# Five chunks of 256, 384, 512, 512 and 384 tokens in place of four of 512

### What is the reference?

```python
# selective scan over 2048 tokens, 512 channels, 16 states for each channel
u    = silu(conv1d_causal_4taps(h @ in_proj_u) + conv_b)
dt   = softplus(dt_proj(u @ x_proj[:128]) + dt_b);  B, C = u @ x_proj[128:]
state = exp(dt * A) * state + (dt * u) * B       # token after token
y    = (sum over states of state * C + D * u) * silu(h @ in_proj_gate)
x    = x + ga * (y @ out_proj)
# mixture of experts: all 64 experts are computed for every token, weighted by W
W    = softmax(top8(h2 @ router))
out  = sum over e of (silu(h2 @ gate_e) * (h2 @ up_e) * W[:, e]) @ down_e + shared expert
x    = x + gb * out
```

### Which lines change?

The chunk sizes become a list, and the number of chunks is its length. Buffers keep 512 columns; every operation, transfer and broadcast takes as many columns (or tiles of 128 tokens) as its chunk has. There are six passes where there were five. The core of the diff:

```diff
-    T = 512
-    CH = L // T
+    SIZES = [256, 384, 512, 512, 384]
+    T = max(SIZES)
+    CH = len(SIZES)
...
+        def start_of(c):
+
+            return sum(SIZES[:c])
+
+        def tiles_of(c):
+
+            return SIZES[c] // P
+
+        def groups_of(c):
+
+            return [range(t, min(t + 2, tiles_of(c))) for t in range(0, tiles_of(c), 2)]
...
-                    nc.gpsimd.tensor_tensor(prod[:, r, e, :], states[:, hf, d, :], c_repl[:, hf, :],
+                    nc.gpsimd.tensor_tensor(prod[:, r, e, 0:SIZES[p]], states[:, hf, d, 0:SIZES[p]],
+                                            c_repl[:, hf, 0:SIZES[p]],
...
-                        nc.gpsimd.tensor_tensor(y[:, d, :], y[:, d, :], prod[:, r, e, :],
+                        nc.gpsimd.tensor_tensor(y[:, d, 0:SIZES[p]], y[:, d, 0:SIZES[p]], prod[:, r, e, 0:SIZES[p]],
...
-                v.tensor_tensor(d_bu[:, r], dtu[:, 2 * r:2 * r + 2, :],
-                                b_row.to_broadcast([P, 2, T]), ALU.mult) \
+                v.tensor_tensor(d_bu[:, r, :, 0:SIZES[p]], dtu[:, 2 * r:2 * r + 2, 0:SIZES[p]],
+                                b_row.to_broadcast([P, 2, SIZES[p]]), ALU.mult) \
...
-                v.tensor_tensor_scan(states[:, hf, d, :], da_bank(p, i, c, e)[:], d_input[:, e, :],
+                v.tensor_tensor_scan(states[:, hf, d, 0:SIZES[p]], da_bank(p, i, c, e)[:, 0:SIZES[p]],
+                                     d_input[:, e, 0:SIZES[p]],
...
-                    last = mm(gate_ps[q][:], w_gu[:, s, k * 2 * P:k * 2 * P + P], h_moe[:, k, :],
+                    last = mm(gate_ps[q][:, 0:SIZES[m]], w_gu[:, s, k * 2 * P:k * 2 * P + P], h_moe[:, k, 0:SIZES[m]],
...
-                    last = mm(out_ps[k][:], w_down[rows, s, k * P:(k + 1) * P], inter[rows, s % 2, :],
+                    last = mm(out_ps[k][:, 0:SIZES[m]], w_down[rows, s, k * P:(k + 1) * P], inter[rows, s % 2, 0:SIZES[m]],
...
-                    nc.scalar.activation(c_th[:], c_th[:], ACT.Exp)
+                    nc.scalar.activation(gb_tmp[:], c_th[:], ACT.Exp)
```

More of the change, by code:

```diff
@@ L62, in adaln_mamba_moe @@
     GU = KH * 2 * P
+    assert sum(SIZES) == L and all(size % P == 0 and size > P for size in SIZES)
     assert N == HALVES * BODIES and PAIRS == QUARTERS + 1 and DB == 4 and KH == 2 and R == P \
@@ L157, in adaln_mamba_moe, with groups_until @@
         b_ps_first = bank[5]
+        def start_of(c):
[4 more added lines that the diff above has]
+            return [range(t, min(t + 2, tiles_of(c))) for t in range(0, tiles_of(c), 2)]
+        def groups_until(c):
+            return sum(len(groups_of(e)) for e in range(c))
         def b_in_psum(p, i):
@@ L544, in _, with modulate @@
             sca.wait_ge(dve_setup, 1)
-            def modulate(dst, ps, cj, sj, k, done):
-                nc.scalar.activation(dst[:, k, :], ps[:], ACT.Identity, bias=col(sj, k), scale=col(cj, k)) \
+            def modulate(c, dst, ps, cj, sj, k, done):
+                nc.scalar.activation(dst[:, k, 0:SIZES[c]], ps[:, 0:SIZES[c]], ACT.Identity, bias=col(sj, k), scale=col(cj, k)) \
                     .then_inc(done, 1)
@@ L620, in start_y @@
                 for b in range(DB):
-                    last = nc.scalar.activation(y[:, b, :], u[:, b, :], ACT.Copy, scale=d_sk[:, b:b + 1])
+                    last = nc.scalar.activation(y[:, b, 0:SIZES[p]], u[:, b, 0:SIZES[p]], ACT.Copy, scale=d_sk[:, b:b + 1])
                 last.then_inc(y_started, 1)
@@ L644, in pair_tanh @@
                 rows = rows_of(j)
-                nc.scalar.activation(act[rows, q, :], gate_ps[q][rows, :], ACT.Tanh, scale=0.5).then_inc(th_ready, 1)
+                nc.scalar.activation(act[rows, q, 0:SIZES[m]], gate_ps[q][rows, 0:SIZES[m]], ACT.Tanh, scale=0.5).then_inc(th_ready, 1)
             def outputs(m):
@@ L656, in router @@
                     sca.wait_ge(negmax_ready, p + 1)
-                    for t in range(TT):
+                    for t in range(tiles_of(p)):
                         nc.scalar.activation(e_val[:, t, :], logits[:, t, 0:E], ACT.Exp,
                                              bias=neg_max[:, t:t + 1])
-                    nc.scalar.activation(sh_th, logits[:, :, E:E + 1], ACT.Tanh, scale=0.5) \
+                    nc.scalar.activation(sh_th[:, 0:tiles_of(p), :], logits[:, 0:tiles_of(p), E:E + 1], ACT.Tanh, scale=0.5) \
                         .then_inc(e_val_ready, 1)
@@ L808, in _, with norm_stats @@
             post_step, post_sync = steps(dve_post, 0)
-            def norm_stats(step, sync, src, first):
-                for t in range(TT):
+            def norm_stats(step, sync, src, first, tiles):
+                for t in range(tiles):
                     step(v.bn_stats(stats[:, first + t, :], src[:, t, :]))
                 sync()
-                for t in range(TT):
+                for t in range(tiles):
                     step(v.bn_aggr(mean_var[:, first + t, :], stats[:, first + t, :]))
@@ L837, in norm_root, with norm_apply @@
                     sync()
-            def norm_apply(dst, src, first, ready):
-                for t in range(TT):
+            def norm_apply(dst, src, first, tiles, ready):
+                for t in range(tiles):
                     last = v.tensor_scalar(dst[:, t, :], src[:, t, :], mean_var[:, first + t, 0:1],
@@ L978, in pair_gate @@
                 rows = rows_of(j)
-                v.scalar_tensor_tensor(act[rows, q, :], act[rows, q, :], 1.0, gate_ps[q][rows, :], ALU.add, ALU.mult) \
+                v.scalar_tensor_tensor(act[rows, q, 0:SIZES[m]], act[rows, q, 0:SIZES[m]], 1.0,
+                                       gate_ps[q][rows, 0:SIZES[m]], ALU.add, ALU.mult) \
                     .then_inc(act_ready, 1)
@@ L997, in pair_weigh @@
                 rows = rows_of(j)
-                v.tensor_tensor(inter[rows, q, :], gate_ps[q][rows, :], w_rep[rows, s, :], ALU.mult).then_inc(inter_ready, 1)
+                v.tensor_tensor(inter[rows, q, 0:SIZES[m]], gate_ps[q][rows, 0:SIZES[m]], w_rep[rows, s, 0:SIZES[m]],
+                                ALU.mult).then_inc(inter_ready, 1)
             def finish(m):
                 x = x_mid[m % 2]
-                for k in range(TT // 2):
-                    dve.wait_ge(oT_ready, m * (TT // 2) + k + 1)
-                    v.tensor_tensor(x[:, 2 * k:2 * k + 2, :], x[:, 2 * k:2 * k + 2, :],
-                                    out_t_ps[k][:].rearrange("p (t h) -> p t h", h=H), ALU.add) \
+                for k, group in enumerate(groups_of(m)):
+                    tiles = slice(group.start, group.stop)
+                    dve.wait_ge(oT_ready, groups_until(m) + k + 1)
+                    v.tensor_tensor(x[:, tiles, :], x[:, tiles, :],
+                                    out_t_ps[k][:].rearrange("p (t h) -> p t h", h=H)[:, 0:len(group), :], ALU.add) \
                         .then_inc(out_ready, 1)
@@ L1030, in residual @@
                     dve.wait_ge(stored, (p - 1) * 16 + FREE)
-                for k in range(TT // 2):
-                    tiles = slice(2 * k, 2 * k + 2)
-                    dve.wait_ge(attn_ready, p * (TT // 2) + k + 1)
-                    v.tensor_tensor(x[:, tiles, :], bank[6 + k][:].rearrange("p (t h) -> p t h", h=H),
+                for k, group in enumerate(groups_of(p)):
+                    tiles = slice(group.start, group.stop)
+                    dve.wait_ge(attn_ready, groups_until(p) + k + 1)
+                    v.tensor_tensor(x[:, tiles, :],
+                                    bank[6 + k][:].rearrange("p (t h) -> p t h", h=H)[:, 0:len(group), :],
@@ L1286, in pre_piece @@
                     pe.wait_ge(xn_ready, c + 1)
-                    for t in range(TT):
+                    for t in range(tiles_of(c)):
                         last = nc.tensor.transpose(piece_bank(index)[:, t * P:(t + 1) * P],
@@ L1295, in pre_piece @@
                             pe.wait_ge(conv_in, 16 * 3)
-                        in_proj_piece(first + KH + b, b)
+                        in_proj_piece(c, first + KH + b, b)
                     if c == 1 and k == conv_slots(c, b)[2]:
@@ L1384, in out_transposes @@
                 pe.wait_ge(ofm_ready, (m + 1) * KH)
-                for t in range(TT):
+                for t in range(tiles_of(m)):
                     for k in range(KH):
@@ L1397, in attn_out @@
                     pe.wait_ge(w_out_gated, 1)
[L1398 removed]
+                for half, group in enumerate(groups_of(p)):
                     for b in range(DB):
                         pe.wait_ge(gated, p * DB + b + 1)
[L1401 removed]
+                        for t in group:
                             last = mm(bank[6 + half][:, (t % 2) * H:(t % 2 + 1) * H],
@@ L1443, in project @@
                 def project(b, rows, dst):
-                    return mm(dst, w_xp[:, b, rows], u[:, b, :], start=(b == 0), stop=(b == DB - 1))
+                    return mm(dst, w_xp[:, b, rows], u[:, b, 0:SIZES[0]], start=(b == 0), stop=(b == DB - 1))
```

(2 more changed lines are left out.)

214 lines of the change are left out of this document (112 added, 102 removed).

### What did one profiled run look like?

How to read it: one execution, slowest core, us unless ns; L and a number is a source line. 1 busy time by engine, 2 the same in 40 slices (tenths; PEclk the granted TensorE clock), 3 DMA queues, 4 the chain that set the end, 5 groups by cost and what they waited for, 6 DMA issues and landing times.

```text
span 1020.7 us, 9566 instructions
## 1 busy us (share of the span) xinstructions
PE 947.5 (93%) x2416; PEld 428.4 (42%) x2416; DVE 832.2 (82%) x1167; ACT 383.8 (38%) x618; POOL 614.1 (60%) x542
## 2 busy tenths in 40 slices
PE   7788976889989999889999999899999999999997
PEld 3333422434434445434344446344444554444443
DVE  5998998999998897999999879999999663334443
ACT  3446555244444443444444343444444111111111
POOL 3288676679787894679878784699999600000000
PEclk9989999989999999999999999999999999999999
DMA  5121112245444453354445552445555323444441
GB/s 192 55 82 62 63 65 73 99 134 160 143 138 141 139 165 115 98 166 154 132 132 155 149 174 82 145 160 182 164 183 167 114 77 119 128 129 128 130 128 52
DMA packets 84507, 129.57 MB, mean 127 GB/s; under 512 B 11740, under 2 KB 32860, under 8 KB 84324
## 3 DMA queue, kind: packets, MB, share of 16 engines
q1 hardware_dynamic: 84144, 128.41, 39.7%
q10 hardware_dynamic: 308, 0.54, 0.2%
HBM read 126.01 MB, written 2.90 MB: 126 GB/s over the span
## 4 chain that ended last, share of the span: by engine, by line
PE 66%; DVE 23%; issue 6%; ACT 2%; POOL 1%; DMA 0%; DVEq 0%; SPq 0%; ACTq 0%; POOLq 0%
PE bank L1351 18%; PE bank L1362 18%; PE bank L1340 18%; DVE states L971 8%; DVE d_bu L956 5%; PE bank L1379 3%; PE bank L1311 2%; PE bank L1271 1%; PE bank L1402 1%; DVE bank L929 1%; DVE bank L988 1%; PE bank L1301 1%; POOL prod L493 1%; DVE act L979 1%; PE bank L1237 1%
## 5 line engine op out<-in xcount | busy, mean ns | idle before, releaser
L493 POOL TENSOR_TENSOR prod<-states,c_repl 128x512 f32<-128x512 f32 x256 | 329.6, 1293 | 138.4 <-DVE states L971 120.5
L971 DVE TENSOR_TENSOR_SCAN states<-bank,carry,d_bu 128x512 f32<-128x512 f32 x248 | 314.1, 1278 | 3.6 <-DVE d_bu L956 2.6
L629 ACT ACTIVATE bank<-dt,a_neg 128x512 f32<-128x512 f32 x256 | 176.0, 690 | 253.0 <-DVE states L971 252.8
L502 POOL TENSOR_TENSOR y<-y,prod 128x512 f32<-128x512 f32 x192 | 246.4, 1284 | 21.8 <-issue 0.3
L1340 PE MATMUL bank<-h_moe,w_gu 128*128 128x512 f32 x512 | 244.8, 600 | 10.9 <-DVE inter L998 10.8
L1351 PE MATMUL bank<-h_moe,w_gu 128*128 128x512 f32 x512 | 243.9, 599 | 10.5 <-DVE bank L988 10.5
L1362 PE MATMUL bank<-inter,w_down 128*128 128x512 f32 (+1 forms) x528 | 248.3, 593 | 1.4 <-DVE inter L998 1.4
L645 ACT ACTIVATE act<-bank 128x512 f32<-128x512 f32 x132 | 78.6, 595 | 260.8 <-PE bank L1340 235.7
L1351 PEld LDWEIGHTS bank<-h_moe,w_gu 128*128 128x128 f32 x512 | 97.4, 191 | 135.3 <-issue 120.1
L1340 PEld LDWEIGHTS bank<-h_moe,w_gu 128*128 128x128 f32 x512 | 94.6, 191 | 140.0 <-issue 139.4
L1362 PEld LDWEIGHTS bank<-inter,w_down 128*128 128x128 f32 (+1 forms) x528 | 99.7, 190 | 123.7 <-issue 123.2
(11 more groups left out here) (143 smaller groups left out, 530.1 us busy)
## 6 DMA issues: line engine op xcount, KB each, us to landing
w_gu<-pair_w SPq DMA_DIRECT2D x132, 256.0 KB, 2.7
w_rep<-w_scratch SPq DMA_DIRECT2D x264, 128.0 KB, 3.1
w_down<-pair_w SPq DMA_DIRECT2D x132, 128.0 KB, 2.6
b_rep<-bc_scratch SPq DMA_DIRECT2D x64, 256.0 KB, 3.7
c_repl<-bc_scratch SPq DMA_DIRECT2D x64, 256.0 KB, 3.7
x_tok<-x_in SPq DMA_DIRECT2D x4, 512.0 KB, 4.5
out_dram<-x_mid SPq DMA_DIRECT2D x4, 512.0 KB, 2.8
w_in<-in_proj SPq DMA_DIRECT2D x1, 1024.0 KB, 6.7
```

Source lines behind the costliest of these rows:

```text
L493: nc.gpsimd.tensor_tensor(prod[:, r, e, :], states[:, hf, d, :], c_repl[:, hf, :], ALU.mult).then_inc(prod_done[hf], 1)
L502: nc.gpsimd.tensor_tensor(y[:, d, :], y[:, d, :], prod[:, r, e, :], ALU.add).then_inc(acc_done, 1)
L629: nc.scalar.activation(da_bank(p, i, c, e)[:], dt[p % 2][:, d, :], ACT.Exp, scale=a_neg[:, d, bass.ds(i * HALVES + c // 2, 1)]).then_inc(d ...
L971: v.tensor_tensor_scan(states[:, hf, d, :], da_bank(p, i, c, e)[:], d_input[:, e, :], carry[:, d, bass.ds(i * HALVES + hf, 1)], ALU.mult, ...
```

### What were the times without the change?

| | before |
|---|---|
| median of three runs | 1021.53 us |
| profiled execution, its own time | 1022.52 us |
| span in the trace | 1020.7 us |
| PE, busy and share of the span | 947.5 us, 93% |
| DVE (VectorE) | 832.2 us, 82% |
| POOL (GpSimd) | 614.1 us, 60% |
| ACT (ScalarE) | 383.8 us, 38% |
| chain that ended last, by engine | PE 66%, DVE 23%, issue 6% |

### What was expected?

In full combined passes it took PE and DVE as full (50 of 50 us), POOL at 47.5. Passes 118 + 159 + 200 + 212 + 196 + 165 = 1050 us, put at 1046 for shorter seams; range 1015 to 1068 us.

### Faster or slower?

Run time went up by 3.4%.

The changed kernel takes 1056.31 us (median of four runs, 1054.05 to 1059.71) against 1021.54: a ratio of 1.0343, interval 1.033 to 1.0356. It is slower by 3.4%. The profiled execution took 1057.34 us, with a span of 1055.5.

The account below looks back on a forecast made before the run.

Parts of the forecast that it names:

- the price of one more combined pass: Fourth combined pass, scan 384 beside experts 256: claimed to cost 159 us.
- what the rest returns: Shorter first scan, drain and other combined passes: claimed to return about 130 us against the extra pass.
- First scan: Scan-only pass, 256 columns instead of 512: work after setup nearly halves, setup shortens; output projection at about 118 us.
- Drain of 384 columns: Experts alone at the end: a pair falls from 5.15 to about 3.9 us, drain from 208 to some 165 us.
- Scan 384 beside experts 512: Last combined pass: held by PE's 5.15 us a pair, about 196 us.
- Scan 384 beside experts 256: First combined pass: bound by POOL, 138 us plus a seam, 159 us.
- Scan 512 beside experts 384: Second combined pass: saves on PE but not on POOL, about 200 us.
- 512 beside 512: Combined pass with both sizes unchanged: stays at 212 us.
- The 4 us taken off the sum: Whole kernel: 1046 us predicted, a little under the 1050 us sum, because seams of smaller chunks shorten.
- The way to faster: Combined passes scale with columns, 715 us; total about 998 us. Chance of faster by over 0.2%: 0.19.

### Why was the prediction right, and where its steps missed?

The forecast was 1046 us, a range of 1015 to 1068, slower with a chance of 0.76. Measured were 1056.3 us, slower by 3.4%. The forecast of a net loss rested on the price of one more combined pass (159 us) against what the rest returns (130 us), and both came close: 160.7 and 126.0 us; which engine holds two of the passes did not come as forecast, so the good prices of these two are luck. **The main cause: a fifth chunk needs a fourth combined pass, and that pass costs 160.7 us, while the shorter ends return only 54.0 and 46.9 us and the other three combined passes only 25.1.** With the same new code and four equal chunks of 512 the kernel took 1021.7 us, so the sizes alone do it. (A combined pass works the scan of one chunk beside the experts of the chunk before; below, the even part of a pass is the stretch from the first scan of its second body of four quarters to its last scan; a cut is a run of the changed kernel in which one engine does an operation on 128 columns only.)

- **First scan: 118 us expected, 122.0 measured** (176.0 before). Right in kind, 4 us optimistic. The step said that the work after the setup nearly halves; it fell by a bit over a third, from 128.2 us to 81.8. The setup did shorten: the first scan starts at 40.2 us instead of 47.8.
- **Drain of 384 columns: 165 expected, 161.4 measured** (208.3 before). A pair of experts takes 3.87 us where it was put at about 3.9. With the down matmuls on 128 columns the drain fell by another 30.4 us, so TensorE holds it.
- **Scan 384 beside experts 512: 196 expected, held by TensorE; 192.3 measured.** The binder was right: in its even part TensorE is busy for 138.6 of 140.7 us. A cut of its down matmuls took 21.9 us from the pass, a cut of VectorE's work 0.4 and one of GpSimd's nothing (192.8). And with a scan of 256 in this place the even part still took 138.2 us. A quarter less of scan was worth only 4.9 us of 197.2.
- **Scan 384 beside experts 256: 159 expected, 160.7 measured, but not for the reason given.** The step that failed is the sentence that this pass "is then bound by POOL: 138 us plus a seam". With GpSimd's additions on 128 columns its busy time in the even part fell from 107.7 to 81.0 us and the part itself from 124.1 to 123.9. VectorE is busy there for 117.1 of 124.1 us, and with 6.5 us less of its work it took 119.2. Only about half of that gain is sure to be VectorE's: with GpSimd's work cut in both runs the same cut took 2.5 us, and the rest is two waits for the next chunk's convolution, 1.2 and 1.1 us, that this run didn't have. Two things stand close behind VectorE. Its second scan of a quarter then waits for ScalarE's decay, which can only follow the scan before; and 2 us of the gain come back as GpSimd's queue after the last scan. The pace of GpSimd (four operations of 1.02 us and the carries, 4.2 us a quarter) was rightly computed: after the last scan, where it waits for nobody, it starts a product every 2.10 us, and a quarter has two. By that pace its 28 quarters would fill, as an estimate, 117.6 of the 124.1 us, so it was close, but not the binder. That 159 came near 160.7 is luck: GpSimd's price for the pass happens to lie near what VectorE and its waits take. The VectorE side was not summed: two scans of 1.01 us, a d_bu of 0.93 and three pair operations of 0.42 come to 4.2 us a quarter by duration too, or 3.77 from start to start, since their records overlap; and the pieces of the next chunk, which still has 512 columns, come on top. It is these pieces that make VectorE slower than GpSimd here.
- **Scan 512 beside experts 384: 200 expected, 201.5 measured; again VectorE comes first, not GpSimd.** The cut of GpSimd's work took 2.0 us from the even part of 152.6, all in one body of four quarters that with TensorE's down matmuls cut instead also took 1.9 us less; that of VectorE's took 6.1, both together 9.2. The whole pass lost 3.0, 2.3 and 11.1 us by these cuts. With VectorE's cut alone the way behind the last scan grew from 12.4 to 15.6 us, as GpSimd had fallen behind; with both it was 11.7. So one cut alone runs into the next engine. Here too the number was right by luck.
- **512 beside 512: 212 expected, 217.5 measured.** The 212 was a mean over the three passes of before, which take 218.4, 220.9 and 197.2: the last one has no next chunk to prepare. This is the largest term of the miss in the sum (1050 against a span of 1055.5); the first scan adds 4.0 and the two passes above 3.2, and the drain and scan 384 beside experts 512 give 3.6 and 3.7 back. The 4 us taken off the sum because seams of smaller chunks shorten went the wrong way.
- **The way to faster**, combined passes that scale with their columns (715 us for the four), didn't come: they take 772 us. Two things stand between. A pass goes by the engine that is slowest for its pair of sizes, not by the mean of the two: the split 256, 512, 512, 512, 256, which makes the sizes more unequal, took 1061.0 us, its combined passes 813.7 where the mean would give 801. And an instruction has a part that doesn't shrink: VectorE's products take 691 ns at 512 columns and 423 at 256, so about 155 ns are fixed (691 less twice the difference of 268). VectorE is busy 35.6 us longer for 241 more instructions. On the fixed part the Trainium skill, "VectorE: DVE Perf Modes", section on the TRN2 errata, has the formula (N + 151) / 0.96 ns for a float32 tensor_tensor add, and 691 ns for 512 columns; an estimate by that formula for 256 columns is 424 ns. This trace's products of the same shapes, 691 and 423 ns, agree.

GpSimd's longer busy time has a further source. In the first pass TensorE sums over the states; in combined passes GpSimd does, and the columns scanned there grew from 1536 to 1792, its additions from 192 of 512 to 256 of 512 or 384 columns.

VectorE's 7 us of idle time in the even part of 384 beside 256 end almost all with ScalarE: 2.9 us with its part of the next chunk's convolution, which itself waits for TensorE's projection, 2.9 with the tanh of two pairs and 0.6 with a decay and a copy of B. Not settled is what each of these would be worth. With GpSimd's and VectorE's work both cut, VectorE was idle for 10.9 us of 121.4 there, and no run here changed ScalarE's work or the order of these pieces.

### What carries over to other kernels?

Smaller chunks at the ends of a software pipeline shorten its filling and its emptying, but they pay for one more pass; price that pass by the busiest engine for its own pair of sizes, with the fixed part of each instruction, and sum every engine that stands close to the first before you name one (here VectorE with 117.1 us of 124.1, GpSimd with 107.7 and TensorE with 100.4). Two stages of different sizes beside each other can leave the gain of the smaller one unused, where the engine of the larger one keeps the time: a quarter less of scan was worth 4.9 us of 197.2 beside experts of 512, which keep TensorE full, while a quarter less of experts was worth 17 to 19 us of 218.4 and 220.9 beside a scan of 512. When a cut of one engine's work gives little, look at the even part and at the tail of the pass apart, and cut the second engine too: here single cuts gave 3.0 and 2.3 us and the pair 11.1.

### What did the runs show of the hardware?

The granted TensorE clock was lower on the mean in the combined passes that TensorE doesn't fill: it is 0.97 of full speed in the even part of 384 beside 256 and 0.94 in that of 512 beside 384, against 0.98, 1.00 and 0.99 in the three of before. A mean between the two levels (1.2 and 2.4 GHz) says that it stood at the lower one for a part of the stretch. TensorE was busy for 81 and 89% of these two, for 95 to 98% of the three before. In a body of four quarters of 384 beside 256 in which VectorE waited for nothing of TensorE's the lower level cost nothing: 15.6 us at 0.89 and at 1.00 alike. It did show in another body of the same pass: 23.0 us at 0.89 in one run and 20.7 at 1.00 in another with the same VectorE work. There TensorE was busy for 17.3 us instead of 14.7, its projection of the next chunk came later, and by way of ScalarE VectorE waited 2.5 us. In three more runs, with 1.1 us more of VectorE work in it, the body took 22.3 to 23.2 us at 0.80 to 0.89. No run set the clock by itself, so this is a fit and not an isolated cost.

With the down matmuls at 128 columns a pair in the drain takes 3.03 us against 3.87, so its four down matmul records went by in about 0.45 us, 0.11 us from start to start. Each of their weight loads is recorded with 190 ns, and the loads start 0.11 us apart too: they overlap each other and the matmuls, and didn't keep the records apart.
